# The first feed-forward stage by pairs of experts instead of by token tiles

### Which function is being tuned?

```python
gate_logits = xf @ gate_w.T
top_vals, top_idx = jax.lax.top_k(gate_logits, 2)
w = jax.nn.softmax(top_vals, axis=-1)
y_all = jnp.einsum('td,eod->teo', xf, expert_w) + expert_b[None, :, :]
y_sel = jnp.take_along_axis(y_all, top_idx[:, :, None], axis=1)
out = jnp.sum(y_sel * w[:, :, None], axis=1)
```

### What does the change do?

The expert matmuls of the first stage now go by chunk: all 8 tiles for chunk 0, then all 8 for chunk 1, and so on. The loads, casts and low parts are reordered to fit: chunk 0 is loaded from ScalarE's queue ahead of everything else there, GpSimd makes all low parts of the weights, VectorE makes the first low part of the activations, and the transposes of tiles 4 to 7 and their gate go between the results of chunk 0. Four matmuls on the identity are added after the first transposes. VectorE weights the results in the new order, so a tile of `x` is finished only in chunk 3; the next layernorm's first half stands after tile 4 of chunk 3. The second feed-forward stage keeps its order.

```diff
@@ -72,7 +72,7 @@
 CONTEXT_AT = {1: 11, 0: 0}
 
 
-Y_ORDER = [("y", 0, t, c) for t in range(NT) for c in range(CHUNKS)] \
+Y_ORDER = [("y", 0, t, c) for c in range(CHUNKS) for t in range(NT)] \
     + [("absorb_k", i) for i in range(4)] + [("index_gate", 0)] + [("absorb_v", i) for i in range(4)] \
     + [("latent_kv", 0), ("index_gate", 1), ("latent_kv", 1)] \
     + [("latent_q", m, half) for half in range(2) for m in range(2)]
...
-T_ORDER = ffn_turns(0, 0) + [("xnT", 1, i) for i in range(4)] + [("values",)]
+T_ORDER = [("xnT", 0, i) for i in range(4)] + [("wT", 0, half) for half in range(2)] + [("xnT", 1, i) for i in range(4)] + [("values",)]
...
@@ -375,6 +376,13 @@
             engine.tensor_tensor(wlo[f][:, c, :, :], wraw[:, c, :, :], whi[:, c, :, :].bitcast(F32), ALU.subtract) \
                 .then_inc(wlo_ready[c], 1)
 
+        def low_activations(engine, f, i):
+
+            engine.wait_ge(xhi_ready, 4 * f + i + 1)
+            cols = slice(256 * i, 256 * i + 256)
+            engine.tensor_tensor(xlo[:, :, cols], xraw[:, :, cols], xhi[:, :, cols].bitcast(F32), ALU.subtract) \
+                .then_inc(xlo_first if f == 0 and i == 0 else xlo_ready, 1)
+
         def hi_scratch(half):
 
             return qT[QB:P, half, BANK:T].bitcast(F32R)
@@ -391,7 +399,7 @@
                 sp.dma_start(x[:, 2 * i:2 * i + 2, :], x_v[:, 2 * i:2 * i + 2, :]).then_inc(x_in[i], 16)
             sp.dma_start(wgate[:, :, :], a["gate_w"]).then_inc(gate_in, 16)
             sp.dma_start(bexp[:, :], a["expert_b"]).then_inc(gate_in, 16)
-            for c in range(CHUNKS):
+            for c in range(1, CHUNKS):
                 sp.dma_start(wraw[:, c, :, :], a["expert_w"][:, c, :, :]).then_inc(wexp_in[c], 16)
             sp.dma_start(wqcT, a["W_qc"]).then_inc(absorb_in, 16)
...
@@ -444,20 +452,11 @@
                                pattern=[[-1, P]], channel_multiplier=1).then_inc(ident_made, 1)
             pool.iota(iota8[:, :, :], [[0, NT], [1, E]], base=0, channel_multiplier=0,
                       allow_small_or_imprecise_dtypes=True).then_inc(iotas_made, 1)
-            def low_activations(f, i):
-
-                pool.wait_ge(xhi_ready, 4 * f + i + 1)
-                cols = slice(256 * i, 256 * i + 256)
-                pool.tensor_tensor(xlo[:, :, cols], xraw[:, :, cols], xhi[:, :, cols].bitcast(F32), ALU.subtract) \
-                    .then_inc(xlo_ready, 1)
-
-
-            low_activations(0, 0)
-            low_weights(pool, 0, 1, wexp_in)
-            low_weights(pool, 0, 3, wexp_in)
-            low_activations(0, 1)
-            low_activations(0, 2)
-            low_activations(0, 3)
+            low_weights(pool, 0, 0, wexp_in)
+            for i in range(1, 4):
+                low_activations(pool, 0, i)
+            for c in range(1, CHUNKS):
+                low_weights(pool, 0, c, wexp_in)
             pool.wait_ge(ident_made, 1)
             pool.tensor_copy(identb[:, :], ident[:, :]).then_inc(masks_made, 1)
             settle(pool.memset(causal[:, :], 0.0))
...
@@ -602,26 +601,30 @@
                 act.wait_ge(loaded[c], 16)
                 act.copy(whi[:, c, :, :], wraw[:, c, :, :]).then_inc(whi_ready, 1)
 
-            def ffn(f, n):
-
-                for half in range(2):
-                    for i in range(2):
-                        split_drain(f, n, 2 * half + i)
-                    if f == 0 and half == 0:
-                        high_weights(1, wexp_in)
-                        root(0, 1)
-                        for c in range(2, CHUNKS):
-                            high_weights(c, wexp_in)
-                    act.wait_ge(gap_ready, 2 * f + half + 1)
-                    act.activation(egap[:, 4 * half:4 * half + 4], gap[:, 4 * half:4 * half + 4], ACT.Exp) \
-                        .then_inc(egap_ready, 1)
-                    if f == 1 and half == 0:
-                        root(2, 1)
-                    drain(t_use(("wT", f, half)), wT[:, BANK * half:BANK * (half + 1)], lambda b: b[0:E, :])
-
+            def routed(f, half):
+
+                act.wait_ge(gap_ready, 2 * f + half + 1)
+                act.activation(egap[:, 4 * half:4 * half + 4], gap[:, 4 * half:4 * half + 4], ACT.Exp) \
+                    .then_inc(egap_ready, 1)
+
+            def weights_drain(f, half):
+                drain(t_use(("wT", f, half)), wT[:, BANK * half:BANK * (half + 1)], lambda b: b[0:E, :])
+
+            act.dma_start(wraw[:, 0, :, :], a["expert_w"][:, 0, :, :]).then_inc(wexp_in[0], 16)
             root(0, 0)
             high_weights(0, wexp_in)
-            ffn(0, 0)
+            split_drain(0, 0, 0)
+            split_drain(0, 0, 1)
+            root(0, 1)
+            split_drain(0, 0, 2)
+            split_drain(0, 0, 3)
+            routed(0, 0)
+            high_weights(1, wexp_in)
+            weights_drain(0, 0)
+            routed(0, 1)
+            weights_drain(0, 1)
+            for c in range(2, CHUNKS):
+                high_weights(c, wexp_in)
             root(1, 0)
 
             def gate_drain(half):
...
@@ -736,7 +739,13 @@
                         high_weights(2 * (v % 2) + c, wexp_again)
             drain(t_use(("sumsT", 1)), rT[:, 1, :], lambda bank: bank[:, :])
             root(2, 0)
-            ffn(1, 2)
+            for half in range(2):
+                for i in range(2):
+                    split_drain(1, 2, 2 * half + i)
+                routed(1, half)
+                if half == 0:
+                    root(2, 1)
+                weights_drain(1, half)
 
 
         @block.tensor
...
@@ -786,22 +795,28 @@
                                        start=(k == 0), stop=(k == KD - 1))
                 mm.then_inc(use[1], 1)
 
+            def expert(f, t, c):
+                use = y_use(("y", f, t, c))
+                bank = begin(use)
+                if t == 0:
+                    pe.wait_ge(whi_ready, CHUNKS * f + c + 1)
+                    pe.wait_ge(wlo_ready[c], f + 1)
+                if t % 2 == 0 and c == 0:
+                    pe.wait_ge(xhi_ready, 4 * f + t // 2 + 1)
+                    if f == 0 and t == 0:
+                        pe.wait_ge(xlo_first, 1)
+                    else:
+                        pe.wait_ge(xlo_ready, t // 2 if f == 0 else 4 + t // 2)
+                cols = slice(t * P, (t + 1) * P)
+                for k in range(KD):
+                    pe.matmul(bank, xhi[:, k, cols], whi[:, c, k, :], start=(k == 0), stop=False)
+                    pe.matmul(bank, xhi[:, k, cols], wlo[f][:, c, k, :], start=False, stop=False)
+                    mm = pe.matmul(bank, xlo[:, k, cols], whi[:, c, k, :], start=False, stop=(k == KD - 1))
+                mm.then_inc(use[1], 1)
+
             def experts(f, t):
                 for c in range(CHUNKS):
-                    use = y_use(("y", f, t, c))
-                    bank = begin(use)
-                    if t == 0:
-                        pe.wait_ge(whi_ready, CHUNKS * f + c + 1)
-                        pe.wait_ge(wlo_ready[c], f + 1)
-                    if t % 2 == 0 and c == 0:
-                        pe.wait_ge(xhi_ready, 4 * f + t // 2 + 1)
-                        pe.wait_ge(xlo_ready, 4 * f + t // 2 + 1)
-                    cols = slice(t * P, (t + 1) * P)
-                    for k in range(KD):
-                        pe.matmul(bank, xhi[:, k, cols], whi[:, c, k, :], start=(k == 0), stop=False)
-                        pe.matmul(bank, xhi[:, k, cols], wlo[f][:, c, k, :], start=False, stop=False)
-                        mm = pe.matmul(bank, xlo[:, k, cols], whi[:, c, k, :], start=False, stop=(k == KD - 1))
-                    mm.then_inc(use[1], 1)
+                    expert(f, t, c)
 
             def weights_turn(f, half):
                 use = t_use(("wT", f, half))
...
@@ -830,12 +845,41 @@
                 bias(f, 3)
                 experts(f, 7)
 
+            def warm(n):
+                for _ in range(n):
+                    pe.matmul(C[:, 0:P], ident[:, :], ident[:, :], start=True, stop=True)
+
             pe.wait_ge(ident_made, 1)
-            for _ in range(WARM_UP):
-                pe.matmul(C[:, 0:P], ident[:, :], ident[:, :], start=True, stop=True)
+            warm(WARM_UP)
             xnT_turn(0, 0)
+            warm(4)
             gate(0, 0, 0)
-            ffn(0, 0)
+            for t in range(2):
+                expert(0, t, 0)
+            xnT_turn(0, 1)
+            for t in range(2, 4):
+                expert(0, t, 0)
+            gate(0, 0, 1)
+            for t in range(4, 6):
+                expert(0, t, 0)
+            weights_turn(0, 0)
+            for t in range(6, 8):
+                expert(0, t, 0)
+            for t in range(2):
+                expert(0, t, 1)
+            weights_turn(0, 1)
+            bias(0, 0)
+            for t in range(2, 8):
+                expert(0, t, 1)
+            bias(0, 1)
+            for t in range(4):
+                expert(0, t, 2)
+            bias(0, 2)
```

(66 more changed lines are left out.)

### Where does the old version spend its time?

How to read it: one execution, slowest core, us unless ns; L and a number is a source line. 1 busy time by engine, 2 the same in 40 slices (tenths; PEclk the granted TensorE clock), 3 DMA queues, 4 the chain that set the end, 5 groups by cost and what they waited for, 6 DMA issues and landing times.

```text
span 527.5 us, 7961 instructions
## 1 busy us (share of the span) xinstructions
PE 508.8 (96%) x2636; PEld 348.5 (66%) x2636; DVE 341.3 (65%) x755; ACT 251.2 (48%) x533; POOL 215.2 (41%) x183
## 2 busy tenths in 40 slices
PE   5799999999999999999999999999999989999997
PEld 5688787485665665665665665665665568788875
DVE  4977884525776776666676676676676852358765
ACT  3320105556467567567567566567566462313000
POOL 1520014577347537537538438438438015101000
PEclk9698999997999999999999999999999999999899
DMA  8940002000000000000000000000400000000010
GB/s 284 382 123 0 1 27 75 2 0 2 0 1 1 1 1 0 0 0 0 0 0 0 0 0 0 0 0 0 159 1 0 1 1 1 1 0 1 21 41 20
DMA packets 6157, 15.12 MB, mean 29 GB/s; under 512 B 1392, under 2 KB 3960, under 8 KB 5752
## 3 DMA queue, kind: packets, MB, share of 16 engines
q1 hardware_dynamic: 6136, 14.84, 8.1%
HBM read 13.79 MB, written 1.05 MB: 28 GB/s over the span
## 4 chain that ended last, share of the span: by engine, by line
PE 85%; DVE 5%; ACT 4%; issue 2%; POOL 2%; DMA 1%; SPq 1%; ACTq 0%; DVEq 0%; POOLq 0%
PE TB L1036 13%; PE C L1054 13%; PE S L801 6%; PE S L802 6%; PE S L803 6%; PE S L1021 5%; PE S L1123 5%; PE S L1017 4%; PE S L1019 4%; PE S L1018 4%; PE M L980 2%; PE C L773 2%; PE TB L1044 2%; PE S L872 1%; PE M L984 1%
## 5 line engine op out<-in xcount | busy, mean ns | idle before, releaser
L706 ACT ACTIVATE probs<-S,negmax 128x256 f32<-128x256 f32 (+7 forms) x128 | 94.9, 742 | 74.4 <-DVE negmax L1381 73.7
L1349 DVE COPY pT<-TB 128x512 f32<-128x512 f32 (+3 forms) x135 | 79.8, 591 | 52.6 <-PE TB L1036 51.5
L1036 PEld LDWEIGHTS TB<-ident,probs 128*128 128x128 f32 x576 | 62.8, 141 | 58.0 <-issue 43.2
L1381 DVE TENSOR_REDUCE negmax<-S 128x1 f32<-128x256 f32 (+7 forms) x128 | 96.8, 756 | 6.4 <-PE S L1028 3.1
L1036 PE MATMUL TB<-ident,probs 128*128 128x128 f32 x576 | 95.6, 282 | 5.2 <-DVE pT L1349 1.6
L1054 PE MATMUL C<-pT,values 128*64 128x512 f32 (+3 forms) x384 | 80.0, 507 | 0.1
L1235 DVE SCALAR_TENSOR_TENSOR x<-S,wts,x 128x256 f32<-128x256 f32 x128 | 61.9, 484 | 19.8 <-PE S L803 16.6
L494 POOL TENSOR_TENSOR turned<-qT,rows 64x512 f32<-64x512 f32 x32 | 40.9, 1277 | 63.9 <-ACT swapped L662 62.7
L1021 PE MATMUL S<-keysT,qT 128*128 128x128 f32 (+2 forms) x192 | 58.9, 389 | 0.8 <-DVE ctxT L1290 0.7
L801 PE MATMUL S<-whi,xhi 128*128 128x512 f32 x128 | 55.1, 430 | 3.1 <-DVE wlo L375 3.1
L802 PE MATMUL S<-wlo,xhi 128*128 128x512 f32 x128 | 53.0, 414 | 0.0
(11 more groups left out here) (171 smaller groups left out, 800.6 us busy)
## 6 DMA issues: line engine op xcount, KB each, us to landing
wq_room<-in_expert_w SPq DMA_DIRECT2D x8, 512.0 KB, 6.7
pT<-in_W_qc SPq DMA_DIRECT2D x1, 2048.0 KB, 12.5
pT<-in_W_o SPq DMA_DIRECT2D x1, 2048.0 KB, 18.1
x<-in_x SPq DMA_DIRECT2D x4, 256.0 KB, 3.6
wq_room<-in_W_qr SPq DMA_DIRECT2D x1, 1024.0 KB, 8.8
ctxT<-in_W_idx SPq DMA_DIRECT2D x1, 1024.0 KB, 4.8
out<-x SPq DMA_DIRECT2D x3, 256.0 KB, 2.1
pT<-in_W_kc SPq DMA_DIRECT2D x1, 512.0 KB, 14.0
```

The source lines that it names most:

```text
L706: act.activation(probs[:, u % 4, 0:P * (qt + 1)], S[u % 2][:, 0:P * (qt + 1)], ACT.Exp, bias=negmax[:, u % 4:u % 4 + 1], accum_out=sums[:, ...
L1036: mm = pe.transpose(bank[:, k * P:(k + 1) * P], probs[:, v % 4, kt * P:(kt + 1) * P], ident[:, :])
L1349: dve.tensor_copy(dst, src_of(bank)).then_inc(free, 1)
L1381: dve.tensor_reduce(negmax[:, u % 4:u % 4 + 1], S[u % 2][:, 0:P * (qt + 1)], AX.X, ALU.max, negate=True).then_inc(negmax_ready, 1)
```

### How fast was the old version?

| what | value |
|---|---|
| time, three executions | 526.36, 530.17, 530.77 us; median 530.17 us |
| span of the profiled execution | 527.5 us |
| TensorE busy | 508.8 us (96%) |
| VectorE, ScalarE, GpSimd busy | 341.3, 251.2, 215.2 us (65%, 48%, 41%) |
| mean granted TensorE clock over the span | 0.977 of full speed |
| the same from 10 to 15, 15 to 20 and 20 to 25 us | 0.76, 0.56, 0.78 |
| the same from 40 to 50 us | 0.83 |
| the same from 50 to 75 us | 1.00 |

### What happened to the run time?

Slower: a run takes 0.72% more time than it did.

The changed kernel took 532.9 us in the median, against 528.67 us for the kernel before beside it: a ratio of 1.0072, 95% interval 1.0048 to 1.0096. It is slower by about 0.7%, some 3.8 us. The profiled execution took 532.78 us, with a span of 531.1 us against 527.5 before. Ratios here leave out executions that lie over 1.5% above the fastest of the same kernel (here four of the changed kernel's twenty, at 537 to 541 us), so a median over all of them can lie higher than its ratio says.

What follows compares the result with a forecast made beforehand. The prediction took TensorE to bound the stage around the change; its terms, -2.5 - 3.1 - 1.3 + 1.5 + 2.5, summed to about -3 us, giving 527 us, with 521 to 532 in 8 of 10 cases.

Steps and rivals of the forecast that it cites:

- the start: Start of the stage: chunk 0 loaded first on another queue, so gate and experts start some 2.5 us earlier.
- TensorE's wait of 3.10 us for a low part of the weights: At 23.12 us, among the expert matmuls: later chunks' low parts have time, so the wait goes, -3.1 us.
- The slow matmuls: Some seven expert matmuls behind the 3.1 us wait, stepping at 0.43 us instead of 0.24, go: -1.3 us.
- two waits of TensorE for a free result bank: Expert matmuls: later routing weights and four banks cost about 1.5 us at tile 4, again at second half's routing; sum +1.5.
- TensorE's wait for the next layernorm at the end of the stage: Transposes at 76.60 us wait some 2.5 us for the next layernorm's first half, moved to the stage's end: +2.5 us.
- The case named for a slower end: Stage's end: layernorm held up like the 4.08 us operation on a 128x4 tile, clock falls again in that hole; about 534 us.

### Why was the prediction wrong?

The forecast was 527 us, 3 us faster, within 521 to 532; measured were 532.9 us against 528.67, by the ratio (1.0072, 1.0048 to 1.0096) 3.8 us slower. The sum had five terms.

The term that failed was the start: "gate and experts can start some 2.5 us earlier", since the first chunk of the expert weights (chunk 0) would arrive early. It did arrive early (cast at 7.40 us instead of 10.37), but the first expert matmul came 2.94 us later (17.91 instead of 14.97). That is a miss of 5.4 us out of 6.8 us in all, and it turned the sign. The forecast followed the weights and left out what their early arrival does to the activations, which were the longer chain: the load ran beside that of `x`, which landed at 5.13 us instead of 3.69, and GpSimd's subtraction for the chunk then fell on VectorE's normalisation, which took 3.41 us instead of 1.38. With nothing but the chunk's load put back behind that of `x`, the first expert matmul came at 13.68 us and the kernel took 529.54 us, ratio 1.0002 (0.9971 to 1.0034). With the subtraction moved from GpSimd to VectorE and the early load kept, the normalisation took 1.38 us again and the first expert matmul came at 14.18 us. So the main cause of the measured outcome is that late start, and of its two parts the clash with GpSimd (2.03 us) is larger than the later landing of `x` (1.44 us). Behind both, the gate's matmuls ran at half clock: 3.42 us, against 1.85 with the subtraction moved. Four identity matmuls, added by the change ahead of the gate, also stand in that chain for 1.7 us; no run leaves them out, but they are there too in the run that undoes the load alone and has no loss.

TensorE's wait of 3.10 us for a low part of the weights, -3.1 us in the sum, went as forecast.

The slow matmuls were forecast at -1.3 us and came out at -0.64 us net: the seven behind the old wait went, and with them eight behind the second half's gate (from 42.7 us) that the sum did not have, but eight behind the new wait at tile 4 and two more behind the late start came. The forecast took slow matmuls off without putting on those behind the wait that it foresaw itself; that the net is a gain at all is owed to the eight that it did not have, which is luck.

The forecast named two waits of TensorE for a free result bank, about 1.5 us at tile 4 (the fifth of eight, with four banks) and another at the routing of the second half of the tokens, and the sum has +1.5 us once. They came at 1.28 and 0.18 us, the first from the cause named: ScalarE's Exp behind its copies. With the Exp ahead of the copies that wait was gone, but that edit alone gave 537.38 us (ratio 1.0147, 1.0073 to 1.0221): in its trace the clock fell to half behind the wait at the end of the stage. With a part of the next weight product moved into that wait as well, the kernel took 525.27 us, ratio 0.9936 (0.9910 to 0.9961).

TensorE's wait for the next layernorm at the end of the stage, +2.5 us, came at +2.04 us on the profile: 1.67 us of waiting and 0.37 us of slower transposes. The forecast named some 3.6 us of work on VectorE and took 2.5 of them as waiting, without saying what hides the rest. Filling that wait with a part of the next product, and nothing else, gave 529.91 us, ratio 1.0022 (0.9987 to 1.0057), an interval that just overlaps the changed kernel's.

The case named for a slower end was a layernorm held up by GpSimd and a clock that falls in the hole, at 534 us. The profiled execution of the changed kernel shows neither: the operation on 128x4 in the half that matters took 0.17 us, and the clock stayed at 1.00 behind the hole. The fall did occur behind the same wait in the trace with the Exp moved, and in the trace with the subtraction moved to VectorE, and cost 8.1 us in each, so the danger was rightly named; it is not what made the profiled execution of the changed kernel slower.

The new order of the experts is itself no loss: with the load of chunk 0 put back and the wait at the end filled the kernel is 0.4% faster than before (525.61 us, ratio 0.9959, 0.9927 to 0.9991). What the change lost, it lost at the two ends of its stage.

### What carries over to other kernels?

An operand that is made to arrive early sets off its own work early: look at which engine and which port that work takes, and whether the true first chain (here `x`, its normalisation and the transposes) runs there at that time. When an order is turned so that everything finishes late together, whatever needs the first finished part has to wait; give the bottleneck engine independent work for that spot. And a short idle time of TensorE has to be priced with the matmuls that may run at a lower clock behind it, not by its own length alone: here 1.67 us of waiting was followed by 8.1 us of loss in two of four traces.

### What was not expected of the hardware?

With the Exp moved alone, TensorE's clock fell some 2 us behind a wait of 1.67 us and then stood at 0.50 (1.2 GHz) for about 17 us, from 78 to 95 us, in a stretch in which TensorE was busy throughout: 64 matmuls of 64 columns took 12.95 us there instead of 7.09. The run with the subtraction moved to VectorE shows the same, at 0.50 to 0.52 from 75 to 90 us. In two other executions, those of the changed kernel and of the one with chunk 0 loaded late, the same wait of 1.67 us left the clock at 1.00. With the wait filled it stayed at 1.00 in all three traces. What decides between the two stays open. Four matmuls on the identity put ahead of the gate (L850, 1.92 us) did not raise the clock in the changed kernel: it was 0.50 from 10 to 20 us.
